# Column maxima subtracted later in each batch, statistics moved on VectorE, and loads and set-up work dealt out differently at the start

### What is the reference?

```python
x = x + 0.5 * ffn(layernorm(x))          # soft mixture of slots
x = x + mixer(layernorm(x))              # in projection, long convolution, gate, out projection
x = x + 0.5 * ffn(layernorm(x))          # the same weights again

def ffn(x):                              # x: 32 x 256 x 128
    xn, se = rms_norm(x, gamma_x), rms_norm(slot_embeds, gamma_slot)   # se: 512 slots x 128
    logits = einsum('bsd,etd->bset', xn, se)
    slots = einsum('bsd,bset->betd', xn, softmax(logits, over tokens))
    processed = gelu(slots @ w1) @ w2                                  # hidden 512
    return einsum('bnd,bsn->bsd', processed, softmax(logits, over slots))

def mixer(x):                            # residual inside; layernorm, in_w, silu gate
    x_proj, z = split(layernorm(x) * ln_g + ln_b) @ in_w.T + in_b
    kernel[l, d] = sum_n exp(l * logA[d, n]) * C * B * dt              # 256 lags, 16 states
    return clip((causal_conv(x_proj, kernel) * silu(z)) @ out_w.T + out_b + x, -10, 10)
```

### What does the change do?

On TensorE the less_colmax matmuls go behind the second quarter of `project`, not the first. In FFN1 `turn_mixer` moves ahead of that second quarter and waits for the column maximum, which has read the same bank; on ScalarE the copy mT goes ahead of E_dh. In FFN2 `project_gated` goes behind one quarter of `hidden`, not two. On VectorE the statistics and the variance of batch `i+3` both stand ahead of the first row maximum, with one-element memsets between them, and the mixer's variance ahead of E_dl. At the start only the first eighth of x is loaded ahead of the first transpose; the others are issued in steps -2, -1 and 0. Slot and state weights are issued from ScalarE. `decay`, `w1_parts`, `gains`, `w2_scale` and the bias rows change their steps, and the decay powers and the response are made in 8 parts, not 4, so that the Toeplitz loads begin at step 13, not 9. The loop of FFN1 begins at step 11, not 7.

```diff
# TensorE
+                if has(2):
+                    pe.wait_ge(cmax_s, i + 3)
                 pe.wait_ge(xm_s, i - 1)             # turn_mixer
...
-                    hidden(base, i, has, HORDER[:2])
+                    hidden(base, i, has, HORDER[:1])
                 if side and not first:
                     project_gated(i, has)
                 if has(0):
-                    hidden(base, i, has, HORDER[2:])
+                    hidden(base, i, has, HORDER[1:])
...
                     project(base, i, 0)
-                if has(2):
-                    for t in range(TT):
-                        less_colmax(base, i, t)
                 if side and first:
                     turn_mixer(i, has)
                 if has(0):
                     project(base, i, 1)
+                if has(2):
+                    for t in range(TT):
+                        less_colmax(base, i, t)
+                if has(0):
                     project(base, i, 2)
# ScalarE, FFN1
                     combine_weights(0, i, has)
-                    slot_weights(0, i, has)
                 if has(-2):
                     act.wait_ge(mT_ps, i - 1)
                     act.activation(mT[:, :], bankT[:, 0, :], ACT.Copy).then_inc(mT_s, 1)
                 if has(2):
+                    slot_weights(0, i, has)
                     exact_slot_weights()
# VectorE
                     stats(i + 3)
                     dve.wait_ge(bn_s, i + 4)
+                    dve.memset(pause[:, :], 0.0)
+                    variance(base, i, nxt)
...
                     dve.wait_ge(mixed, i + 4)
+                    dve.memset(pause[:, :], 0.0)
+                    stats(i + 3)
+                    dve.wait_ge(bn_s, i + (NB + 4))
+                    dve.memset(pause[:, :], 0.0)
+                    variance(base, i, nxt)
                 if has(2):
                     row_maxima(base, i, 0)
-                if side:
-                    stats(i + 3)
-                    dve.wait_ge(bn_s, i + (NB + 4))
...
-                if has(3):
-                    variance(base, i, nxt)
...
                     mixer_stats(i)
                     dve.wait_ge(mbn_s, i)
+                    dve.memset(pause[:, :], 0.0)
+                    mixer_variance(i, nxt, has)
# SyncE
-            for c in range(XCH):
-                sp.dma_start(x[...c...], x_dram[...c...]).then_inc(x_in_s[c], 16)
+            load_x(0)
...
                 turns(0, n - 1)
-                if n == 8:
+                for c in {-2: (1, 2), -1: (3, 4), 0: (5, 6, 7)}.get(n, ()):
+                    load_x(c)
+                if n == RESP:                       # RESP = 12
# GpSimd
-                if i_is(i, 1):
-                    gains()
-                if type(i) is int and 2 <= i < 6:
+                if i_is(i, -2):
+                    gains()
...
+                if type(i) is int and 2 <= i < 2 + PARTS:      # PARTS = 8
                     response(i - 2)
```

More of the change, by code:

```diff
@@ L82, in macaron_kernel @@
     XPAD = 16
+    RESP = 12
+    PARTS = 8
     XCH = 8
@@ L139, in macaron_kernel @@
         turn = sb("turn", [P, 1])
+        pause = sb("pause", [P, 1])
         cscale = sb("cscale", [P, 1])
@@ L331, in tile @@
             return x[:, bass.ds(t, n), :]
-        FFN1 = dict(first=-3, loop_from=7, loop_to=NB - 3, last=NB + 2)
+        FFN1 = dict(first=-3, loop_from=11, loop_to=NB - 3, last=NB + 2)
         FFN2 = dict(first=-3, loop_from=2, loop_to=NB - 4, last=NB)
@@ L422, in load_toeplitz, with load_x @@
                 sp.dma_start(toep_slot(c % RING)[:, :, part, :], src).then_inc(toep_s[c % RING], 16)
-            sp.dma_start(raw_se[:, :, :], slot_embeds.rearrange("e t d -> (e t) d")
-                         .rearrange("(s p) d -> p s d", p=P)).then_inc(w_se, 16)
-            for c in range(XCH):
+            def load_x(c):
                 sp.dma_start(x[:, c * XB * TT:(c + 1) * XB * TT, :],
                              x_dram[:, c * XB * TT:(c + 1) * XB * TT, :]).then_inc(x_in_s[c], 16)
[L429 to L443, removed]
@@ new lines, in _ @@
+            load_x(0)
+            sp.dma_start(raw_w1[:, :], w1).then_inc(w_w1, 16)
+            sp.dma_start(raw_w2[:, :, :], w2.rearrange("(k p) d -> p k d", p=P)).then_inc(w_w2, 16)
+            sp.dma_start(raw_in[:, :, :], in_w.rearrange("(r p) d -> p r d", p=P)).then_inc(w_io, 16)
+            sp.dma_start(grow[:, :], ln_g.partition_broadcast(P)).then_inc(w_io, 16)
+            sp.dma_start(brow[:, :], ln_b.partition_broadcast(P)).then_inc(w_io, 16)
+            for r in range(2):
+                sp.dma_start(inb[:, r:r + 1], in_b[r * P:(r + 1) * P].rearrange("(p o) -> p o", o=1))\
+                  .then_inc(w_io, 16)
@@ L446, in _ @@
+            sp.dma_start(raw_out[:, :], out_w).then_inc(w_io, 16)
+            sp.dma_start(obias[:, :], out_b.partition_broadcast(P)).then_inc(w_io, 16)
             for n in range(-2, NB):
                 turns(0, n - 1)
-                if n == 8:
+                for c in {-2: (1, 2), -1: (3, 4), 0: (5, 6, 7)}.get(n, ()):
+                    load_x(c)
+                if n == RESP:
                     sp.wait_ge(resp_s, 4)
                     sp.dma_start(resp_dram[:, :, :], respp[:, :, :]).then_inc(resp_out, 16)
-                if n == 9:
+                if n == RESP + 1:
@@ L454, in _ @@
                     sp.wait_ge(outT_s, 1)
-                if 9 <= n < 9 + 2 * EARLY:
-                    load_toeplitz((n - 9) // 2, (n - 9) % 2)
+                if RESP < n <= RESP + 2 * EARLY:
+                    load_toeplitz((n - RESP - 1) // 2, (n - RESP - 1) % 2)
             for c in range(EARLY, NCH):
@@ L500, in link @@
                 pool.wait_ge(pool_seq, count[0])
-            pool.wait_ge(se_floor, 1)
-            pool.tensor_tensor(sef[:, :], ms[:, :], mhalf[:, :], ALU.pow).then_inc(se_scale, 1)
             def decay():
@@ L537, in response @@
             def response(q):
-                n = NS // 4
+                n = NS // PARTS
                 pool.wait_ge(powers_s, (q + 1) * n)
@@ L620, in body1 @@
                 if i_is(i, -3):
-                    decay()
-                if i_is(i, 0):
+                    pool.wait_ge(se_floor, 1)
+                    pool.tensor_tensor(sef[:, :], ms[:, :], mhalf[:, :], ALU.pow).then_inc(se_scale, 1)
+                if i_is(i, 1):
                     pool.wait_ge(n2_s, 1)
@@ L625, in body1 @@
                 xn_parts(0, i, par, has)
-                if i_is(i, -2):
+                combine_parts(0, i, par, has)
+                if i_is(i, -3):
                     pool.wait_ge(b2_s, 1)
@@ L630, in body1 @@
                     w1_parts()
-                combine_parts(0, i, par, has)
+                    decay()
+                if i_is(i, -2):
+                    gains()
                 if has(-1):
                     mixer_tokens(i, 1 - par, has)
-                if i_is(i, 1):
-                    gains()
-                if type(i) is int and 2 <= i < 6:
+                if type(i) is int and 2 <= i < 2 + PARTS:
                     response(i - 2)
-                if i_is(i, 6):
+                if i_is(i, 2 + PARTS):
                     response_parts()
@@ L678, in _ @@
         def _(act):
+            act.dma_start(raw_se[:, :, :], slot_embeds.rearrange("e t d -> (e t) d")
+                          .rearrange("(s p) d -> p s d", p=P)).then_inc(w_se, 16)
             act.dma_start(gslot[:, :], gamma_slot.partition_broadcast(P)).then_inc(w_g, 16)
@@ L681, in _ @@
             act.dma_start(gxcol[:, :], gamma_x.rearrange("(d o) -> d o", o=1)).then_inc(w_w1, 16)
+            for dst, src in ((Alog, A_log), (Bp, B_param), (Cp, C_param)):
+                act.dma_start(dst[:, :], src).then_inc(w_ssm, 16)
+            act.dma_start(ldt[:, :], log_dt.rearrange("(d o) -> d o", o=1)).then_inc(w_ssm, 16)
             act.wait_ge(w_se, 16)
@@ L685, in _ @@
             e.then_inc(se_sum, 1)
-            act.wait_ge(w_ssm, 64)
-            act.activation(expA[:, :], Alog[:, :], ACT.Exp).then_inc(ssm_exp, 1)
-            act.activation(expdt[:, :], ldt[:, :], ACT.Exp).then_inc(ssm_exp, 1)
             act.wait_ge(w_w1, 32)
@@ L693, in _ @@
             act.activation(w2sq[:, :, :], raw_w2[:, :, :], ACT.Square).then_inc(wsum_s, 1)
+            act.wait_ge(w_ssm, 64)
+            act.activation(expA[:, :], Alog[:, :], ACT.Exp).then_inc(ssm_exp, 1)
+            act.activation(expdt[:, :], ldt[:, :], ACT.Exp).then_inc(ssm_exp, 1)
             def decay_powers(q):
@@ L700, in decay_powers @@
                     act.wait_ge(wsum_s, 1)
-                for n in range(q * NS // 4, (q + 1) * NS // 4):
+                for n in range(q * NS // PARTS, (q + 1) * NS // PARTS):
                     act.activation(powers[:, n, :], lags[:, :], ACT.Exp, scale=logA[:, n:n + 1]).then_inc(powers_s, 1)
@@ L753, in body1 @@
                     projected(0, i)
-                if type(i) is int and 1 <= i < 5:
```

(45 more changed lines are left out.)

### What did one profiled run look like?

How to read it: one execution, slowest core, us unless ns; L and a number is a source line. 1 busy time by engine, 2 the same in 40 slices (tenths; PEclk the granted TensorE clock), 3 DMA queues, 4 the chain that set the end, 5 groups by cost and what they waited for, 6 DMA issues and landing times.

```text
span 1004.1 us, 23689 instructions
## 1 busy us (share of the span) xinstructions
PE 856.6 (85%) x8469; PEld 687.0 (68%) x8469; DVE 737.4 (73%) x2025; ACT 671.1 (67%) x969; POOL 647.9 (65%) x824
## 2 busy tenths in 40 slices
PE   1488888999999999999867379999999999999987
PEld 1255667777777777777767257777777777777775
DVE  3576777888888888888444467788888888888862
ACT  1367677778777787777425256777777777777762
POOL 2548888666766767667320666777777777777640
PEclk8699999999999999999979679999999999999999
DMA  7243244445544243423478033444444444444442
GB/s 197 59 78 54 42 74 86 85 95 115 118 98 101 53 76 76 76 55 60 93 204 230 13 65 65 78 86 86 86 87 86 86 86 86 86 86 86 87 81 48
DMA packets 297547, 88.11 MB, mean 88 GB/s; under 512 B 246048, under 2 KB 297376, under 8 KB 297504
## 3 DMA queue, kind: packets, MB, share of 16 engines
q1 hardware_dynamic: 297072, 87.42, 42.7%
q10 hardware_dynamic: 432, 0.13, 0.1%
HBM read 22.31 MB, written 4.39 MB: 27 GB/s over the span
## 4 chain that ended last, share of the span: by engine, by line
PE 38%; DVE 32%; issue 10%; ACT 6%; POOL 4%; DMA 3%; DVEq 1%; SPq 1%; POOLq 0%; ACTq 0%
PE bankP L1195 10%; DVE colmax L1018 7%; DVE rowmax L955 6%; PE bankS L1185 5%; DVE slots_n L1005 4%; PE bankL L1165 3%; DVE E_dl L1048 3%; DVE ncm L1022 2%; ACT E_dh L722 2%; PE bankP L343 2%; PE bankS L343 2%; DVE ncolmax L1025 2%; DVE nrowmax L957 2%; PE bankT L1241 2%; PE bankS L345 2%
## 5 line engine op out<-in xcount | busy, mean ns | idle before, releaser
L1195 PE MATMUL bankP<-w2s,hT 128*128 128x128 f32 x2048 | 262.9, 280 | 0.0
L1195 PEld LDWEIGHTS bankP<-w2s,hT 128*128 128x128 f32 x2048 | 244.9, 194 | 0.0
L714 ACT ACTIVATE E_c<-bankL,nrowmax,lscale 128x512 f32<-128x512 f32 x128 | 99.5, 778 | 103.4 <-DVE nrowmax L957 95.3
L722 ACT ACTIVATE E_dh<-bankL,lscale 128x512 f16<-128x512 f32 x128 | 81.0, 684 | 110.0 <-PE bankL L1165 110.0
L601 POOL TENSOR_TENSOR E_cp<-E_c,E_cp 128x1024 f16<-128x1024 f32 x64 | 136.3, 2129 | 5.1
L955 DVE TENSOR_REDUCE rowmax<-bankL 128x1 f32<-128x512 f32 x128 | 88.0, 688 | 54.1 <-PE bankL L345 54.0
L1048 DVE TENSOR_TENSOR E_dl<-bankL,E_dh 128x512 f16<-128x512 f32 x128 | 82.5, 686 | 55.2 <-ACT bankL L727 55.1
L583 POOL TENSOR_TENSOR xnp<-xn,zero 128x256 f16<-128x256 f32 x64 | 39.2, 612 | 88.6 <-DVE xn L1034 85.0
L1165 PE MATMUL bankL<-identb,ncolmax 128*128 128x128 bf16 x512 | 40.5, 224 | 64.8 <-DVE ncolmax L1025 64.8
L591 POOL TENSOR_TENSOR turn<-zero 128x1 f32<-128x1 f32 x64 | 12.4, 193 | 113.6 <-DVE slots_n L1005 113.2
L707 ACT ACTIVATE hT<-bankS,hscale 128x512 f32<-128x512 f32 x128 | 81.5, 684 | 4.0 <-PE bankS L345 3.1
(11 more groups left out here) (312 smaller groups left out, 2344.2 us busy)
## 6 DMA issues: line engine op xcount, KB each, us to landing
toep_early<-resp_dram SPq DMA_DIRECT2D x20, 512.0 KB, 4.6
toep_late<-resp_dram SPq DMA_DIRECT2D x12, 512.0 KB, 7.1
x<-in_L_attn_x SPq DMA_DIRECT2D x8, 512.0 KB, 7.3
out_x<-x SPq DMA_DIRECT2D x32, 128.0 KB, 2.0
xT<-xnp SPq DMA_TRANSPOSE x64, 2.9
sT<-slp SPq DMA_TRANSPOSE x64, 3.3
E_cT<-E_cp SPq DMA_TRANSPOSE x64, 4.5
raw_w<-in_L_ffn_w SPq DMA_DIRECT2D x2, 256.0 KB, 6.5
```

Of the source, the lines that this page charges most:

```text
L714: act.activation(E_c[:, t, :], bankL[:, t, :], ACT.Exp, bias=nrowmax[:, t:t + 1], scale=lscale[:, 0:1]).then_inc(Ec_s[t], 1)
L722: e = act.activation(E_dh[:, t, :], bankL[:, t, :], ACT.Exp, scale=lscale[:, 0:1])
L1195: e = pe.matmul(bankP[:, s * D:(s + 1) * D], hT[:, k, s * P:(s + 1) * P], w2s[:, k, :], start=(k == 0 and s == 0), stop=(k == HT - 1), ski ...
```

### What were the times without the change?

| | |
|---|---|
| time, median of 3 | 1006.46 us (1003.74 to 1007.16) |
| profiled execution's own time | 1005.89 us |
| its span | 1004.1 us |
| PE busy | 856.6 us (85%) |
| DVE, ACT, POOL busy | 737.4, 671.1, 647.9 us |
| PE in 0:25, 25:50, 50:75, 75:100 us | 3.01, 10.63, 20.10, 20.28 us |
| PE in 200:300, 300:400 (FFN1) | 93.39, 93.35 us |
| PE in 700:800, 800:900 (FFN2) | 93.99, 93.99 us |
| E_dh, exact E_d, hT activations of 128x512 (L722, L727, L707), mean | 684, 670, 684 ns |
| ACT table load, mean | 1283 ns |
| bankL, L1165, idle before it, all 64 batches | 64.8 us, ended by DVE ncolmax L1025 |

### What was predicted before the run?

TensorE was taken to bound both FFN stages, busy about 94 of each 100 us. Gains of 23 us (FFN2), 9 us (FFN1) and 8 us (start) sum to 40 us, so 966 us, range 946 to 988 us.

### Did it help?

New time over old: 0.9602, so faster.

The changed kernel takes 965.72 us (964.0 to 967.37), the kernel before 1006.02 us measured beside it (1003.74 to 1007.16): ratio 0.9602, interval 0.9576 to 0.9628. The forecast was 966 us, so the sum fits. Most of its terms do not, and the trace shows it at once.

A forecast was written before the change was run, and what follows sets the result against it.

The forecast's parts named there:

- The first FFN stage, forecast at 0.3 us a step, 9 us: FFN1: the later subtraction of the column maxima gains less than in FFN2, 0.3 us for 30 steps, 9 us.
- a ring of 13.1 us: FFN1: E_dh, exact weights, mixer's copies, proch, table load, two gelus, then TensorE's next dispatch; closes at about 13.1 us a step.
- took some 13.35 us: FFN1: the step length before the change, against which the ring of about 13.1 us was set.
- The wait for procl: FFN1: TensorE's wait of 7.6 us in all before the last hidden quarter; no gain was claimed for it.
- The second FFN stage, forecast at 0.76 us a step, 23 us: FFN2: TensorE's 0.76 us waits for ncolmax go; over 30 full steps about 23 us.
- the wait should vanish: FFN2: a second quarter of project, 1.11 us, fills TensorE's 0.76 us gap before the subtraction, which waits for ncolmax.
- The start, forecast at 8 us net: Start: logits some 8 us sooner, gains chain worth 3 to 5 us, load collisions may cost 4 us; net 8 us.
- the collision with later transposes: Start: the loads of x, now issued later, collide with later transposes, which may cost 4 us.
- the 8 less 4 us of the forecast: Start: first logits some 8 us sooner without x loads in front, less 4 us that colliding with later transposes may cost.
- The forecast's 3 to 5 us for the gains chain: Start: near 7 us of GpSimd on the path at 83 to 90 us moves to idler time, worth 3 to 5 us.
- The slower side: Whole kernel: 1025 us if later E_dh stretches each of 64 steps and x loads eat the start's gain; slower 0.05.
- The rival: Both stages: ring through later E_dh, exact weights, proch, table load, gelus stretches 64 steps by 0.3 us; 1025 us, slower 0.05.

### Why the total was right and most of its terms were not

**The main cause.** The largest part of the 40 us comes from the first FFN stage, whose step fell from 13.98 to 13.03 us, and there from the move of VectorE's statistics, the mixer's variance now ahead of E_dl (the low part of the exponentials). The later subtraction of the maxima adds 0.38 us a step to that, but gives a step nothing without it. Before, the mixer's variance came behind E_dl, while GpSimd worked on E_cp, the fp16 halves of the combination weights (2.13 us). Its first instruction, a TENSOR_SCALAR of two fp32 elements that takes 0.17 us undisturbed, took 1.81 us at the median and ended with GpSimd's; procl, the low part of what `project` had left in its PSUM bank, stood behind it, and the last quarter of TensorE's hidden layer, which overwrites that bank, behind procl. With VectorE's order of that stage put back alone, the changed kernel took 990.96 us, 25.2 us more, and its step 13.97 us. With that old order and the same work in instructions of one element, it took 971.91 us: none of them was held (155 ns at most), so 19 of the 25.2 us are the collision itself. The other 6 us are the old places of the two variances without it, together with the three added instructions: the first column maxima came 2.6 us later there, and a step took 13.19 us and not 13.03 us.

This agrees with the Trainium skill, page "SBUF — State Buffer", section "Who interferes with whom": VectorE in a 2-port mode and GpSimd exclude each other for the whole instruction, and tensor_scalar can enter such a mode. The trace shows 1.81 us against 0.17 us, with the end at GpSimd's end. The Trainium skill's page "VectorE: DVE Perf Modes", section "What auto-detection actually checks", has the 2-port mode for fp32 taken when the single source and the destination are in SBUF and their outermost non-unit dimensions are both even or equal. The two-element form was held and the one-element form was not, which fits that rule if one element counts as no such dimension. The trace does not name the mode; it shows only that the shape decides.

**The first FFN stage, forecast at 0.3 us a step, 9 us.** Wrong: it gave 0.95 us a step, 16.7 us between the 13th and the 32nd batch alone. The step of the prediction that failed is its base: the prediction set a ring of 13.1 us (E_dh, the exact weights, proch, a table load and two gelus) against a step that "took some 13.35 us". The starts of the column maxima put the step before at 13.98 us. With that base the same ring gives 0.9 us a step and some 26 us, near the 25.2 us that putting VectorE's order back took away. The ring itself was no limit at 13.1 us: the stage ran at 13.03 us, with TensorE busy for 99.21 of 100 us. The wait for procl was named and given no price, while its cause, the stretched instruction, stood in the trace of before (1.81 us at 299.77 us). And the gain was put down to the subtraction. Moved without the statistics, it gives a step of this stage nothing (13.97 us against 13.98 us): TensorE waits 0.90 us for procl in place of 0.30 us, and no more for ncolmax. Moved on top of the statistics it gives 0.38 us a step: with it put back, and ScalarE's copy of the mixer's input behind E_dh again, the kernel took 980.21 us, 14.5 us more.

**The second FFN stage, forecast at 0.76 us a step, 23 us.** Wrong, and in sign: the step grew from 12.77 to 12.92 us. The step that failed is "the wait should vanish", priced at its whole length. The wait for ncolmax did vanish; 0.76 us came back ahead of project_gated, for VectorE's copy of the turned gate. Both waits belong to rings that close from one step to the next. One goes over three engines: from the subtraction through E_dh, exact weights and E_dl to the copy 4.0 us; project_gated 0.9 us; VectorE's work from upd, which takes its result, to ncolmax 7.4 us, the moved statistics in it; the start of the subtraction 0.2 us: some 12.5 us. The other has the same chain and TensorE's own work in it: 4.1 us from the subtraction to the start of project_gated, and 8.8 us without a wait from there to the next subtraction, 12.9 us. That is the changed kernel's step. The later subtraction and the earlier project_gated both lengthen it, by 1.11 us and by 0.65 us of matmuls, and ncolmax then lies ready 0.6 us before TensorE gets to it. With project_gated put back behind two quarters of hidden the kernel took 958.97 us, with the subtraction put back in this stage 960.28 us, and both ran at 12.61 us a step, 0.31 us less than with both changes. Against the old order's 12.77 us these two runs also have VectorE's moved statistics in this stage. No run put those back here, so how much of the loss of 0.15 us is theirs stays open.

**The start, forecast at 8 us net.** Right in kind, and low if anything. The first logits came at 15.82 us for 28.65 us, the first column maxima 13.0 us sooner and the 13th 19.6 us sooner. The last number holds more than the start: with VectorE's order of the first stage put back the 13th came 7.2 us later, with the subtraction put back there 4.0 us later. An estimate from these: 8 us are left for loads and set-up work if the two add up, 12 us if the second is part of the first. The loads of x in front of the first transpose are 9.4 us of the first 13.0 us, and the collision with later transposes was real: without those loads in front, the next three steps took 46.1 us and not 42.7 us, and 5.0 us were left at the 13th. With all loads issued first again the kernel took 971.57 us, so their move is worth 5.9 us in the end, near the 8 less 4 us of the forecast. The forecast's 3 to 5 us for the gains chain was not measured: no run took the other set-up work apart. Nor was it tried what shortened the convolution by 3.6 us between the 32nd and the 33rd column maximum (94.84 to 91.27 us). It took 90.5 to 92.5 us in every run that starts from the changed kernel, so neither the orders of the first stage nor the loads of x are behind it.

**The slower side.** The rival was a ring stretched by the later E_dh. In the second stage the longest ring does go through it, and the step grew by 0.15 us and not by 0.3 us, but the ring goes on through E_dl, the gate's copy and project_gated, and not through proch, table load and gelus. In the first stage it did not appear. The loads of x took back part of the start's gain and not all.

So 9 us were forecast for the first stage against 25 us, 8 us for the start against 8 to 12 us, nothing for the convolution against 3.6 us, and 23 us for the second stage against a loss of about 2 us from its first column maximum to its last: errors of opposite sign, and a sum that was right by luck.

### What carries over to other kernels?

A wait ahead of an engine's instruction is worth its length only if the chain that ends it isn't a ring through the same step: add up the ring before counting the wait, and look which wait comes next on that engine. Take the length of a step from an instruction that runs once in it, before anything is subtracted from it; 13.35 us in place of 13.98 us hid two thirds of a gain here. Look for tiny instructions with large durations: a two-element VectorE instruction of 1.8 us that ends with GpSimd's costs whatever stands behind it, and here it was cured by moving it off GpSimd's long instruction, and nearly as well by another shape. When two reorderings each close a wait in one ring, try them singly; here they were worse together than either alone (12.92 us a step against 12.61 us).

### What did the runs show that was not expected?

The length of one of VectorE's smallest instructions was set by where it fell: the same TENSOR_SCALAR of 128x2 fp32 took 0.17 us or up to 1.95 us, and split into two of one element each it took 0.15 us for each, inside GpSimd's 2.13 us. A small part of the collision is still there in the changed kernel: nmean takes 0.66 us, not 0.15 us, and ends at 313.20 us beside GpSimd's xnp at 313.17 us. That costs nothing visible there, with TensorE busy for 99 of 100 us.
